# Layer normalisation, first V products and first K unit: the order of the work on three engines written anew

## What was changed

The lists of TensorE, VectorE and ScalarE from the first token to the end of the first K unit are written out one step at a time in a new order. `v_part` takes several parts, `token_sums`, `project`, `collect` and `keep` take single steps, `centre` takes one half, and copying the row of means is a step apart (`token_row`, `mean_row`). The variance and the by-token step of tile 7, the last square parts on VectorE and the last two V evictions now lie inside unit 0. A wait for all square parts is added ahead of the unit's sixth product. No operation is added or left out, and the transfers are as they were. Left out of the diff are bodies that only moved under an `if`.

```diff
--- before.py
+++ after.py
...
+            def token_row(t):
+                e.wait_ge(t_m2, t + 1)
+                e.tensor_copy(mb_s[:, t * 128:(t + 1) * 128], bank(1)[:, 0:128]).then_inc(s_mean, 1)
+
             def centre_token(t):
-                e.wait_ge(t_m2, t + 1)
-                row = mb_s[:, t * 128:(t + 1) * 128]
-                e.tensor_copy(row, bank(1)[:, 0:128]).then_inc(s_mean, 1)
                 e.wait_ge(s_mean, t + 1)
                 x = chunks(t // 2, t % 2)
-                e.tensor_sub(x, x, over_chunks(row)).then_inc(s_cen, 1)
+                e.tensor_sub(x, x, over_chunks(mb_s[:, t * 128:(t + 1) * 128])).then_inc(s_cen, 1)
 
...
-            def centre(i):
+            def mean_row(i):
                 e.wait_ge(t_m2, i + 3)
                 e.wait_ge(s_cen, 2 * i - 2)
-                row = mb_s[:, (i % 2) * TW:(i % 2 + 1) * TW]
-                e.tensor_copy(row, bank(1)[:, 0:TW]).then_inc(s_mean, 1)
+                e.tensor_copy(mb_s[:, (i % 2) * TW:(i % 2 + 1) * TW], bank(1)[:, 0:TW]).then_inc(s_mean, 1)
+
+            def centre(i, k):
                 e.wait_ge(s_mean, i + 3)
-                for k in range(2):
-                    x = chunks(i, k)
-                    e.tensor_sub(x, x, over_chunks(row[:, (1 - k) * 128:(2 - k) * 128])).then_inc(s_cen, 1)
+                x = chunks(i, k)
+                o = (i % 2) * TW + (1 - k) * 128
+                e.tensor_sub(x, x, over_chunks(mb_s[:, o:o + 128])).then_inc(s_cen, 1)
 
...
+            def token_sums(i, *which):
+
+                for j in which:
+                    if j == 0:
+                        e.wait_ge(s_xn, 2 * i + 2)
...
-            def key_sums(*which):
+            def key_sums(q, *which):
 
                 for p in range(2):
-                    e.wait_ge(d_w[1][p], 16)
+                    e.wait_ge(d_w[1][2 * q + p], 16)
                 for i in which:
-                    weight_sum(s_ws, SLOT, 1024, i, 0)
-
-            centre_token(0)
-            centre_token(1)
-            centre_token(2)
-            square_parts(0)
-            centre_token(3)
-            by_token(0)
-            square_parts(1)
-            mean_parts(2)
-            centre(2)
-            by_token(1)
-            scale(0)
-            token_sums(0)
-            for i in range(2, 8):
-                if i < 7:
-                    mean_parts(i + 1)
-                if i == 7:
-                    key_sums(0, 1, 2)
-                square_parts(i)
-                if i < 7:
-                    centre(i + 1)
-                if i == 7:
-                    key_sums(3)
-                scale(i - 1)
-                by_token(i)
-                if i < 5:
-                    token_sums(i - 1)
-            job_sums(1, 1)
-            scale(7)
-
...
+            def collect(u, *which):
+
+                which = which or (0, 1, 2, 3)
+                if u < 2 and 0 in which:
...
+                for j in which:
+                    if j == 0:
+                        e.wait_ge(t_p, 7 * u + 4)
+                        e.wait_ge(a_s, 4 * u + 3)
+                        e.tensor_add(out[1], bank(b + 1), snap(u, 2)).then_inc(s_c, 1)
...
+            token_row(0)
+            centre_token(0)
+            token_row(1)
+            centre_token(1)
+            token_row(2)
+            centre_token(2)
+            square_parts(0)
+            token_row(3)
+            centre_token(3)
+            by_token(0)
+            scale(0)
+            square_parts(1)
+            token_sums(0, 0)
+            mean_parts(2)
+            token_sums(0, 1)
+            mean_row(2)
+            by_token(1)
+            centre(2, 0)
+            scale(1)
+            centre(2, 1)
+            mean_parts(3)
+            token_sums(0, 2, 3)
+            mean_row(3)
+            token_sums(1, 0)
+            centre(3, 0)
+            square_parts(2)
+            mean_parts(4)
+            centre(3, 1)
+            token_sums(1, 1)
+            scale(2)
+            by_token(2)
+            mean_row(4)
+            square_parts(3)
+            mean_parts(5)
+            token_sums(1, 2)
+            centre(4, 0)
+            token_sums(1, 3)
+            centre(4, 1)
+            by_token(3)
+            mean_row(5)
+            token_sums(2, 0)
+            centre(5, 0)
+            token_sums(2, 1)
+            centre(5, 1)
+            token_sums(2, 2)
+            scale(3)
+            square_parts(4)
+            token_sums(2, 3)
+            mean_parts(6)
+            token_sums(3, 0)
+            square_parts(5)
+            token_sums(3, 1)
+            mean_row(6)
+            by_token(4)
+            centre(6, 0)
+            key_sums(0, 0)
+            centre(6, 1)
+            by_token(5)
+            key_sums(0, 1)
+            mean_parts(7)
+            key_sums(0, 2)
+            token_sums(3, 2)
+            key_sums(0, 3)
+            token_sums(3, 3)
+            mean_row(7)
+            key_sums(1, 0)
+            centre(7, 0)
+            square_parts(6)
+            centre(7, 1)
+            scale(4)
+            key_sums(1, 1)
+            token_sums(4, 0)
+            key_sums(1, 2)
+            scale(5)
+            key_sums(1, 3)
+            token_sums(4, 1)
+            by_token(6)
+            token_sums(4, 2)
+            scale(6)
+            token_sums(4, 3)
+            square_parts(7)
+            token_sums(5, 0, 1, 2)
+            collect(0, 0)
+            token_sums(5, 3)
+            token_sums(6, 0)
+            by_token(7)
+            scale(7)
+            collect(0, 1)
+            token_sums(6, 1)
+            collect(0, 2)
+            token_sums(6, 2)
+            collect(0, 3)
+            token_sums(6, 3)
+            token_sums(7, 0, 1, 2, 3)
 
             for u in range(NU):
-                collect(u)
+                if u > 0:
+                    collect(u)
                 job, q = u // 4 + 1, u % 4
                 if 1 < job < 7 and q in (1, 2):
                     job_sums(job + 1, q - 1)
...
+            def keep(u, *which):
+
+                b = 3 * (u % 2)
+                for j in which or (0, 1, 2, 3):
+                    e.wait_ge(t_p, 7 * u + (1, 2, 3, 5)[j])
+                    if j == 0:
+                        if u < 2:
+                            e.wait_ge(t_s1, NX)
+                        else:
+                            e.wait_ge(s_c, 4 * before(u) + 3)
+                    if j == 3:
+                        e.wait_ge(s_c, 4 * u + 1)
+                    e.activation(snap(u, min(j, 2)), bank(b + (0, 1, 0, 0)[j]), AF.Copy).then_inc(a_s, 1)
+
+            square(0, 0)
+            square(0, 1)
+            square(1, 0)
+            rstd(0)
+            square(1, 1)
+            evict_v(0, 1)
+            rstd(1)
+            evict_v(2, 3)
             square(2, 0)
             square(2, 1)
-            for i in range(2, 8):
-                rstd(i)
-                if i < 7:
-                    square(i + 1, 0)
-                    square(i + 1, 1)
-                evict_v(2 * i, 2 * i + 1)
-
...
+            square(3, 0)
+            rstd(2)
+            square(3, 1)
+            evict_v(4, 5)
+            rstd(3)
+            square(4, 0)
+            square(4, 1)
+            evict_v(6)
+            square(5, 0)
+            evict_v(7)
+            square(5, 1)
+            rstd(4)
+            evict_v(8)
+            rstd(5)
+            square(6, 0)
+            evict_v(9)
+            square(6, 1)
+            evict_v(10, 11)
+            square(7, 0)
+            square(7, 1)
+            rstd(6)
+            evict_v(12, 13)
+            keep(0, 0, 1, 2)
+            rstd(7)
+            keep(0, 3)
+            evict_v(14, 15)
+
+            for u in range(1, NU):
                 keep(u)
             keep(QU)
 
...
+            def v_part(t, *parts):
+
...
-            mean_token(0)
-            mean_token(1)
-            v_part(0, 0)
-            v_part(1, 0)
-            mean_token(2)
-            square_parts(0)
-            v_part(2, 0)
-            variance(0)
-            mean_token(3)
-            by_token(0)
-            v_part(3, 0)
-            for t in range(4):
-                v_part(t, 1)
-            square_parts(1)
-            for t in range(4):
-                v_part(t, 2)
-            variance(1)
-            v_part(0, 3)
-            v_part(1, 3)
-            mean_parts(2)
-            v_part(2, 3)
-            by_token(1)
-            v_part(3, 3)
-            mean(2)
-            for i in range(2, 8):
-                v_part(2 * i, 0)
-                v_part(2 * i, 1)
-                if i < 7:
-                    mean_parts(i + 1)
-                v_part(2 * i, 2)
-                v_part(2 * i, 3)
-                square_parts(i)
-                v_part(2 * i + 1, 0)
-                if i < 7:
-                    mean(i + 1)
-                v_part(2 * i + 1, 1)
-                variance(i)
-                v_part(2 * i + 1, 2)
```

(247 more changed lines are left out.)

## What the kernel has to compute

```python
def _layernorm(x, axis=-1, eps=1e-5):
    m = jnp.mean(x, axis=axis, keepdims=True)
    v = jnp.var(x, axis=axis, keepdims=True)
    return (x - m) / jnp.sqrt(v + eps)

xn = _layernorm(x, axis=-1)                  # x: (4, 2048, 2048)
q, k, v = (xn @ W.T for W in (Wq, Wk, Wv))   # 16 heads of 128
probs = softmax(q @ k.T * 128 ** -0.5)
attn = (probs @ v) @ Wo.T
base = xn @ W_base.T + b_base                # plus a rank-16 expert product, one expert a token
out = x + attn + base_and_experts
```

## Where the time went without the edit

| | |
|---|---|
| time, median of 3 runs | 994.61 us (994.31 to 995.15) |
| the profiled execution's own time | 993.75 us |
| its span, slowest core (core 2) | 990.8 us, granted clock 0.997 |
| spans of the eight cores | 986.0 to 990.8 us |
| TensorE busy over the span | 958.8 us (97%) |
| VectorE, ScalarE busy | 552.9 us, 434.8 us |
| first product of the first K unit starts | 102.57 us |
| TensorE busy in the slices 0:20, 20:40, 40:60 us | 7.78, 14.65, 17.43 us |
| TensorE busy in 240:600, 600:960, 960:991 us | 357.94, 354.86, 27.18 us |

### Its profile

One profiled execution on the slowest core, in us unless ns is written; L12 is line 12 of the kernel. 1 busy time (PEld: TensorE's weight loads), 2 busy tenths in 40 slices (PEclk: granted clock), 3 DMA queues, 4 the chain that ended last, 5 costly groups with the idle time before them and its releaser, 6 DMA issues.

```text
span 990.8 us, 16429 instructions; the slowest of 8 cores (986.0 to 990.8 us)
## 1 busy us (share of the span) xinstructions
PE 958.8 (97%) x5300; PEld 498.7 (50%) x5348; DVE 552.9 (56%) x834; ACT 434.8 (44%) x460; POOL 58.6 (6%) x109
## 2 busy tenths in 40 slices
PE   4799999999999999999999999999999999999998
PEld 2344448844884488444444444444444444444443
DVE  2398842424242424233766666667777666776554
ACT  2357212111111111124776677777777767871000
POOL 5000101010101000000000000000000000011000
PEclk9899999999999999999999999999999999999999
DMA  9996828391919191649045362543444364219753
GB/s 133 171 157 116 140 73 132 83 159 55 152 61 165 59 157 58 137 166 180 22 99 157 65 175 60 150 103 109 118 128 118 81 176 107 43 30 278 282 176 126
DMA packets 51937, 122.87 MB, mean 124 GB/s; under 512 B 5296, under 2 KB 15536, under 8 KB 50608
## 3 DMA queue, kind: packets, MB, share of 16 engines
q0 software_dynamic: 16496, 58.86, 35.7%
q1 hardware_dynamic: 30752, 54.58, 16.6%
q10 hardware_dynamic: 4608, 8.39, 2.2%
HBM read 141.86 MB, written 38.80 MB: 182 GB/s over the span
## 4 chain that ended last, share of the span: by engine, by line
PE 84%; DVE 5%; DMA 4%; issue 3%; ACT 2%; POOL 1%; DVEq 0%; ACTq 0%; POOLq 0%
PE P L1232 16%; PE PPJ L1332 16%; PE P L1226 12%; PE P L1369 10%; PE PAV L1383 10%; PE P L1443 5%; PE PAV L1232 4%; DMA x_s<-x 3%; PE PAV L1226 3%; PE PAV L1443 2%; PE PPJ L1443 2%; PE PPJ L1171 1%; ACT st_s L1073 1%; DMA w_s<-wb 1%; DVE x_s L638 1%
## 5 line engine op out<-in xcount | busy, mean ns | idle before, releaser
L1073 ACT ACTIVATE st_s<-P,c_s 128x1024 bf16<-128x1024 f32 x205 | 226.6, 1113 | 86.0 <-PE P L1369 82.9
L1332 PE MATMUL PPJ<-x_s,w_s 128*128 128x512 bf16 x840 | 223.5, 379 | 0.1
L783 DVE TENSOR_TENSOR w_s<-w_s,st_s 128x1024 bf16<-128x1024 bf16 x192 | 132.4, 690 | 72.8 <-ACT st_s L1073 70.2
L1232 PE MATMUL P<-x_s,w_s 128*128 128x512 bf16 x760 | 168.6, 379 | 0.3 <-ACT snap_s L1033 0.3
L1369 PE MATMUL P<-q_s,x_s 128*128 128x512 bf16 x503 | 150.3, 379 | 1.9 <-ACT st_s L1073 1.2
L1332 PEld LDWEIGHTS PPJ<-x_s,w_s 128*128 128x128 bf16 x840 | 82.1, 98 | 99.0
L1232 PEld LDWEIGHTS P<-x_s,w_s 128*128 128x128 bf16 x760 | 74.2, 98 | 89.3 <-issue 0.7
L1226 PE MATMUL P<-w_s,x_s 128*128 128x256 bf16 x1056 | 118.7, 273 | 0.0
L1383 PE MATMUL PAV<-st_s,x_s 128*128 128x512 bf16 x389 | 114.5, 379 | 1.6 <-DVE x_s L788 0.4
L1226 PEld LDWEIGHTS P<-w_s,x_s 128*128 128x128 bf16 x1056 | 103.3, 98 | 12.6
L1369 PEld LDWEIGHTS P<-q_s,x_s 128*128 128x128 bf16 x512 | 49.0, 98 | 64.3 <-issue 9.6
(11 more groups left out here) (162 smaller groups left out, 942.8 us busy)
## 6 DMA issues: line engine op xcount, KB each, us to landing
x_s<-x POOLq DMA_DIRECT2D x16, 512.0 KB, 39.3
w_s<-wv POOLq DMA_DIRECT2D x16, 512.0 KB, 14.4
w_s<-wk POOLq DMA_DIRECT2D x16, 512.0 KB, 14.4
ks<-st_s SPq DMA_DIRECT2D x32, 256.0 KB, 3.8
w_s<-wq POOLq DMA_DIRECT2D x16, 512.0 KB, 7.2
x_s<-ks SPq DMA_DIRECT2D x16, 512.0 KB, 3.8
x_s<-vs SPq DMA_DIRECT2D x8, 1024.0 KB, 6.3
w_s<-wb POOLq DMA_DIRECT2D x16, 512.0 KB, 8.8
```

The lines of the kernel that those rows point to most:

```text
L783: e.tensor_add(sumbuf(h), sumbuf(h), pbuf(g)).then_inc(s_coll, 1)
L1073: e.activation(pbuf(g), PS[turn(h, t) % 2][:], AF.Exp, bias=c_s[:, 0:1], scale=SCALE).then_inc(a_turn, 1)
L1232: last = e.matmul(four(out), lhsT=w[:, c * 128:(c + 1) * 128], rhs=xgroup(OF_X[name], g, c), start=(first and c == 0), stop=(c == 7), skip ...
L1332: last = e.matmul(four(bank(b)), lhsT=w[:, c * 128:(c + 1) * 128], rhs=xgroup(OF_X[name], 0, c), start=(c == 0 and name in ("P1", "P5", "P ...
```

## On the chip

The edit cost 1.2% of the run time.

| | before | after |
|---|---|---|
| time, median | 994.73 us (994.31 to 995.39) | 1007.11 us (from 1006.54) |
| ratio after to before, 95% interval | | 1.0123 [1.0107, 1.0139] |
| spans of the eight cores | 986.0 to 990.8 us | 999.1 to 1004.2 us |
| mean granted clock of a core | 0.996 to 1.000 | 0.990 to 0.995 |
| TensorE busy, core 2 | 958.8 us | 962.4 us |

The kernel is 12.4 us slower.

The account below looks back on a forecast made before the run. TensorE was taken to bound the kernel almost everywhere, loads of x before it up to tile 2. Gains of 2.3, 0.9 and 0.3 us sum to 3.5 us, nearly all kept: 994.73 us to 991.2 us, range 988.8 to 994.8.

Parts of the forecast that it names:

- The last variance and by-token step move into the unit and cost the same there; ... 0.3 us: First K unit (unit 0): the moved steps cost the same there, and a wait or two less in it gives 0.3 us.
- `scale` and sums of tile 0 relieve VectorE, so 0.9 us of gaps go: 52 to 103 us: moving them into early idle time relieves VectorE; of 1.05 us TensorE idle, 0.9 us gained.
- Token 4 starts at 43.8 us instead of 46.07 us, 2.3 us gained: Token 4's V products: a shorter chain of about 4.4 us from tile 2's sums starts them 2.3 us earlier.
- Whatever that start gains should reach the end.: From the first K unit's start (102.57 us, 99 us expected) TensorE is busy nearly without gap; nearly all 3.5 us kept.
- The other side: Before unit 0: TensorE waits behind x loads or an overfull VectorE list, clock drops; 996.5 us, slower by over 0.2%: chance 0.08.

## Looking back

### Why the prediction was wrong

991.2 us (988.8 to 994.8) was forecast, 1007.11 us measured. The main cause: ScalarE's evictions of V tokens 14 and 15 moved from 103.05 to 114.33 us; their stores then took 19.0 us from issue to landing beside the next weights' loads, and unit 1 had to wait for them before it could write the staging buffer again. TensorE stood idle for 8.7 us and worked about 4 us at 1.2 GHz (granted clock 0.50) behind it. Giving the two tokens another buffer took the kernel from 1007.1 to 998.7 us and units 0 to 3 from 57.8 to 60.3 us back to 48.8 us; starting the loads later took it to 997.8 us; the late evictions alone, put into the kernel before, made it slower by a ratio of 1.0074 [1.0055, 1.0093]. A second, smaller loss lies before unit 0, where sums of key weights held up the centring: without it the kernel took 1001.8 us. Either loss alone would have carried the time out of the range.

- **"The last variance and by-token step move into the unit and cost the same there; ... 0.3 us" gained.** This step failed. TensorE's work did cost the same (units 0 to 3 took 48.8 us once no store was waited for), but what hangs on it was not followed: last variance, eviction, store, staging buffer, unit 1. The store had 8.6 us of slack before (landed at 115.3 us, buffer written again at 123.9 us), and the move took 11.3 us and lengthened the transfer from 10.9 to 19.0 us.
- **`scale` and sums of tile 0 relieve VectorE, so 0.9 us of gaps go.** Instead the gaps between 52 and 103 us grew from 1.05 to 5.0 us on core 2. VectorE was not too busy (42.5 of those 51 us, 47.0 before): two key sums stood ahead of centring tiles 6 and 7 and waited 4.05 and 1.48 us for weights to land. With the key sums moved behind the centring, unit 0 started at 98.8 us instead of 103.6 us in the median of the cores, and the kernel took 1001.8 us. That the loads of the key weights had to be in by then was not looked at.
- **Token 4 starts at 43.8 us instead of 46.07 us, 2.3 us gained.** The start was well met (43.22 us on core 2), the gain was not there. 46.07 us is one core's number: over the eight cores the kernel before started token 4 at 42.1 to 46.1 us, median 42.6 us, and the kernel after at 43.1 to 44.4 us, median 43.6 us. Core 2 had its x late and a clock of 0.77 in 37 to 52 us; on six of the eight cores that clock was 1.00. So the match on core 2 is with a late core's number and bears out no gain. Here is core 0 of the kernel before and of the kernel after, TensorE from the sums of tile 2 to token 4:

```profile
37.44 0.62 PE L1123 MATMUL P<-x_s,mean_s 128*32 128x256 bf16 x16 [0.41 <-DMA x_s<-x]
...
42.57 1.89 PE L1171 MATMUL PAV<-w_s,x_s 128*128 128x512 bf16 x8 [2.22 <-DVE x_s L616]
```

```profile
39.37 0.62 PE L1216 MATMUL P<-x_s,mean_s 128*32 128x256 bf16 x16 [0.63 <-DMA x_s<-x]
...
44.06 3.57 PE L1266 MATMUL PAV<-w_s,x_s 128*128 128x512 bf16 x8 [2.19 <-DVE x_s L618]
```

  On core 0 the chain shrank from 5.1 to 4.7 us, but the sums of tile 2 that it starts from came later: at 37.0 to 39.4 us before (median 37.5 us), at 38.3 to 39.7 us after (median 38.9 us). They now stand behind all V products of tiles 0 and 1, and between 20 and 40 us these waited 0.8 to 1.9 us for their weights on every core, where no core had waited before; on cores 1, 2 and 3 no wait for x was left ahead of the sums. In the kernel after, core 2, over the first 160 us (us in all, times, longest):

```profile
PE PAV L1266 <- DMA w_s<-wv: 2.6, 4, 1.4
```

  The first eight products of token 4 now take 3.57 us on core 0 instead of 1.89 us, and all eight cores show a clock of 0.77 to 0.89 there. The V products that used to fill the wait had been done ahead of it, and TensorE did only small pieces in it.
- **"Whatever that start gains should reach the end."** A delay ahead of unit 4 did reach the attention: unit 4 starts 13.1 us later on core 2, and the first routing product also (455.3 us to 468.4 us). Of a gain this wasn't shown: with key sums and loads both later, unit 0 starts 1.4 us earlier in the median of the cores, 1.9 us go before the unit's third product, unit 4 starts 0.7 us later (median), and the times (992.6, 992.9 us beside 992.1 to 994.4 us) can't be told from those before. Nor would a gain on core 2 alone have reached the time in full: in the kernel before, core 1 started unit 4 3.4 us ahead of core 2, and its span was only 1.4 us shorter (989.4 and 990.8 us).
- **The other side** was to be x arriving late or a VectorE list that doesn't fit, 996.5 us. The waits for x stayed small (0.9 us on core 2 for the sums of tiles 2 to 7); transfers did decide, but those of V stores and key weights.

Open: the two losses don't add up exactly. With the other buffer and the later key sums together the kernel took 998.1 us, hardly less than with the buffer alone, as on three cores unit 1 then waited for the stores of tokens 12 and 13. The other buffer alone gave back 8.4 us of time where unit 4 came 11.5 us earlier on the latest core, as the stretch from unit 4 to the end took 838.5 to 844 us, differing by core and execution; what in the attention sets that was not tried. Nor is it known how the 19 us divide between the weight loads and the 1 MB cast, which landed at about the same time as the store.

### What to carry to other kernels

Before a producer is moved later, follow it through its copy, its store and the next writer of that buffer, and ask how much slack the store has and what loads it will then meet. In a list that an engine carries out in order, nothing that waits for a transfer belongs ahead of work that another engine needs. Read a start or a gap on all cores before it is made a term of a sum: the slowest core's number holds its own late transfer and low clock.

### What the hardware showed

A 128 KB store took 2.7 to 3.0 us from issue to landing with no weight load under way, 10.9 us when issued at about the same time as four 512 KB loads, and 19.0 us when issued 8.5 us behind the last of them; 17.2 us in the kernel before with the late evictions. In the last case the DMA engines were busy (share 1.40) while the stores were issued, and TensorE stood idle for most of the 10 us after:

```profile
110.00:120.00 10.00, 10.00 (x48) 4.51 (x47) 8.10 (x13) 2.93 (x5) 0.00 (x0) 1.00 1.40 196
120.00:130.00 10.00, 3.02 (x14) 1.18 (x12) 2.42 (x4) 0.56 (x1) 0.00 (x0) 0.79 0.51 119
```

A wait costs more than its length: behind the 8.7 us gap TensorE ran at half clock for about 4 us, and with the filling work done ahead of a short wait, not in it, all eight cores showed a clock of 0.77 to 0.89 from 37 to 52 us, where six had kept 1.00. Over all profiles the new order shows 1.00 there on 2 of 48 cores and the old order on 9 of 16: the kernel before with the late evictions, whose list is the old one up to there, had 0.89 on five cores. No run changed that order alone, so the link is read from the traces and not shown.
